# Layer 1 between attention 0 and the experts: one pass by row with float16 parts, in place of four stages

### What is the reference?

```python
# x: 8 x 512 x 128 (float32). Layer 0 gives x; layer 1:
xn = _layernorm(x)
x = x + _L1_attn_ref(xn, ...) + _L1_ffn_ref(xn, ...)

def _L1_attn_ref(hidden_states, Wq, bq, Wk, bk, Wv, bv, Wo, bo):      # 16 heads of 8, causal
    q, k, v = hidden_states @ Wq.T + bq, hidden_states @ Wk.T + bk, hidden_states @ Wv.T + bv
    ...
    scores = jnp.einsum('bhqd,bhkd->bhqk', q, k) / jnp.sqrt(jnp.float32(HD))
    scores = jnp.where(causal, -jnp.inf, scores)
    ctx = jnp.einsum('bhqk,bhkd->bhqd', jax.nn.softmax(scores, axis=-1), v)
    return ctx.transpose(0, 2, 1, 3).reshape(b, s, h) @ Wo.T + bo

def _L1_ffn_ref(x, gate_w, w1, w2, w3):                              # 8 experts, hidden 352, top 2
    scores = jax.nn.softmax(x2d @ gate_w.T, axis=1)
    top_scores, sel = jax.lax.top_k(scores, 2)
    ...
    # each chosen row, scaled by its score, through its expert e, and added back to its token
    h = jax.nn.silu(xe @ w1[e]) * (xe @ w3[e])
    out = out + h @ w2[e]
```

### Which lines change?

One stage, middle1, takes the place of norm1, route1 and prepare1. In each of its steps it norms row t, turns and projects row t - 1 and stores the parts of row t - 2, and rows are routed in batches of one or two. Each expert has a stretch of 4352 rows (PLACE) of its own in DRAM, so that a copy's place needs only the copies ahead of it; a table gives the experts stage each tile's first row, and the last rows of each stretch are zeroed when the counts are known. q and k of layer 1 are balanced by factors that setup computes from the weights, and split into two float16 parts in three slots. The core of the diff, with remarks added:

```diff
-Q_PARTS = ((0, 0, 1), (0, 1, 0, 2, 0, 1))     # layer 0 float16, layer 1 bfloat16
-K_PARTS = ((0, 1, 0), (0, 0, 1, 0, 2, 1))
+PLACE = T + ROWS                              # rows of sorted1 that each expert owns
+SPARE = TILES[1] - 2 * T // ROWS + 1
+BATCHES = ((0, 1), (1, 2), (3, 2), (5, 2), (7, 1))
+Q_PARTS = (0, 0, 1)
+K_PARTS = (0, 1, 0)
+STACK_ROWS = (SLOTS * 2 * HD, SLOTS * HD)     # 48 and 24
...
 # setup: VectorE (two powers of it on GpSimd)
+dve.tensor_tensor(squared[:, :, :], wraw[:, W_Q1:W_K1 + 1, :], wraw[:, W_Q1:W_K1 + 1, :], ALU.mult)
+dve.tensor_reduce(norms[:, 0, :], squared[:, :, :], X_AXIS, ALU.add)
+...
+pool.tensor_tensor(norms[:, 1, :], norms[:, 2, :], k.half[:, 0:2], ALU.pow)
+pool.tensor_tensor(norms[:, 0, :], norms[:, 1, :], k.half[:, 0:2], ALU.pow)
...
 # k.balance: a factor for each column of q and k
 # mix0: zero fill
-fills = [(dst, a, min(8, TILES[layer] - a)) for layer, dst in enumerate((k.sorted0, k.sorted1))
-         for a in range(0, TILES[layer], 8)]
+fills = [(k.sorted0, a, min(8, TILES[0] - a)) for a in range(0, TILES[0], 8)] + [(k.sorted1[E * PLACE:, :], 0, SPARE)]
...
-def norm1(nc, k):
-def prepare1(nc, k):
-def route1(nc, k):
-def route_and_prepare1(nc, k):
+def middle1(nc, k):                           # steps t = 0..9, no loop; row t, t - 1, t - 2 in one step
+    # VectorE, step t
+    dve.tensor_tensor(x, z_tile[:, t.phase, :, :], x, ALU.add)          # row t: sum, then ln_stats
+    if batch: choose_two(*batch)                                        # about 20 small ops, a batch of 1 or 2 rows
+    dve.tensor_tensor(parts[:, u.par, 1, :, :], vals[:, :, :], parts[:, u.par, 0, :, :], ALU.subtract)   # row t - 2
+    dve.tensor_scalar(vals[:, 0, :], ps[:, QK, :], k.col[:, C_Q1:C_Q1 + 1], k.balance[:, 0:1], ALU.add, ALU.mult)
+    if batch: shares(*batch)
+    dve.tensor_tensor(k.v_all[:, u.n, :, :], ...)                       # row t - 1
+    dve.tensor_copy(k.logits[:, here(u), :], ...)
+    if batch: rows(*batch)                                              # places = rank in the expert + e * PLACE
...
+    tables()                                                            # once, behind the last batch
+    # GpSimd, step t
+    ln_shift(pool, k, mv[:, t.par, :, :], ...)
+    if active(t, 2, B) and batch_of(t - 2): waiting += rows of that batch
+    if waiting: scatter_row(waiting.pop(0))                             # 8 indirect DMAs of 128 rows
+    # ScalarE, step t
+    act.copy(parts[:, u.par, 0, :, :], vals[:, :, :])                   # row t - 2, float16
+    act.activation(k.y[:, u.n * QT + j, :], k.x_sum[:, u.n * QT + j, :], ACT.Identity, bias=shift, scale=rstd)   # x4, row t - 1
+    if batch: act.activation(lowered[:, 0:nt, :], lowered[:, 0:nt, :], ACT.Exp)
+    act.copy(xnT[:, u.par, :], ps[:, TURN + u.par, :])
+    act.activation(vals[:, 1, :], ps[:, QK + 1, :], ACT.Identity, bias=k.balance[:, 2:3], scale=k.balance[:, 1:2])
+    if batch: act.activation(scaled[:, c, first_tile + tile, :], k.y[...], ACT.Identity, scale=share)   # x8 or x16
+    # TensorE, step t: turn row t - 1; ranks of the batch; q, k, v and gate of row t - 1
+    # SyncE: z of row t; three slots for q and three for k of row t - 2; at the end
+    for e in range(E):
+        row = sp.value_load(k.tail_row[0:1, e:e + 1], ...)
+        sp.dma_start(k.sorted1[bass.ds(row, ROWS), :]..., zeros[:, :, :])
...
 # experts1: load of a tile
-sp.dma_start(rows[:, u.phase, :, :], src[bass.ds(u.n * ROWS, ROWS), :]...)
+sp.dma_start(rows[:, u.phase, :, :], src[bass.ds(row_of(u), ROWS), :]...)   # row_of: value_load of k.tile_row
 # attend (layer 1): q and ks are float16, 24 rows loaded of each; the rest of q is set to 0 once
-eng.memset(ks[:, i, :, :], 1.0 / shift)
+eng.memset(ks[:, i, :, :], 1.0 / SHIFT)
+if layer == 1: eng.memset(q[:, i, :, :], 0.0)
-act.activation(probs[...], ps[:, PROB + side, :], ACT.Exp, scale=exp_scale)
+act.activation(probs[...], ps[:, PROB + side, :], ACT.Exp, scale=SCALE ** -2)
```

More of the change, by code:

```diff
@@ L295, in _ @@
             pool.wait_ge(base_set.sem, 33)
+            pool.wait_ge(norms_ready.sem, 1)
+            pool.tensor_tensor(norms[:, 1, :], norms[:, 2, :], k.half[:, 0:2], ALU.pow).then_inc(roots_ready.sem, 1)
+            pool.wait_ge(roots_ready.sem, 1)
+            pool.tensor_tensor(norms[:, 0, :], norms[:, 1, :], k.half[:, 0:2], ALU.pow).then_inc(roots_ready.sem, 1)
         @block.tensor
@@ L808, in _, with scatter @@
                                     ps[:, PT, 0:QT * E].rearrange("p (j e) -> p j e", j=QT)).then_inc(logits_done.sem, 1)
[L811 to L820, removed]
+def scatter(pool, k):
+    for t in range(NT):
+        done = k.scattered[0][t % 4]
+        if t >= 4:
+            pool.wait_ge(done.sem, t // 4 * 16)
+        pool.indirect_dma_start(k.sorted0, bass.IndirectOffsetOnAxis(ap=k.rank_row[:, t:t + 1], axis=0), k.y[:, t, :], None)\
@@ L839, in norm1 @@
+        share_ready, scaled_done, ranked, rows_ready = signal("share_ready"), signal("scaled_done"), signal("ranked"), signal("rows_ready")
+        counted_all, tables_ready = signal("counted_all"), signal("tables_ready")
+        zero_set, tail_out = signal("zero_set"), signal("tail_out", E, 16)
+        DEPTH = 3
+        steps = [Unit(t // 4, t % 4, 4) for t in range(B + DEPTH - 1)]
         block = ctx.enter_context(nc.Block())
         def here(u):
-            return bass.ds(u.n * QT, QT)
+            return slice(u.n * QT, (u.n + 1) * QT)
@@ L844, in _, with batch_of @@
+        def batch_of(u):
+            for n, (row, rows) in enumerate(BATCHES):
+                if u.n == row + rows - 1:
+                    return n, row * QT, rows * QT
+            return None
         @block.sync
         def _(sp):
[L846 to L851, removed]
@@ L853, in _ @@
-            in_steps(sp, B, 1, step, 4)
+            for t in steps:
+                if active(t, 0, B):
+                    if t.past(4):
+                        sp.wait_ge(summed.sem, summed.done(t - 4))
+                    sp.dma_start(z_tile[:, t.phase, :, :], k.z[t.n:t.n + 1, :, :].rearrange("b (j p) d -> p (b j) d", p=P))\
+                      .then_inc(z_in[t.phase].sem, 16)
+                if active(t, 2, B):
+                    u = t - 2
+                    for which, done in enumerate((high_done, low_done)):
+                        sp.wait_ge(done.sem, done.done(u))
+                        for side, stack in enumerate((k.q_stack1, k.k_stack1)):
+                            for slot in range(SLOTS):
+                                if (Q_PARTS, K_PARTS)[side][slot] == which:
+                                    sp.dma_start(stack[u.n, :, slot * HD:(slot + 1) * HD, :], parts[:, u.par, which, side, :])\
+                                      .then_inc(stacked[u.par].sem, 16)
@@ new lines, in _ @@
+            sp.wait_ge(zero_set.sem, 1)
+            sp.wait_ge(tables_ready.sem, 1)
+            for e in range(E):
+                row = sp.value_load(k.tail_row[0:1, e:e + 1], min_val=e * PLACE, max_val=e * PLACE + T)
+                sp.dma_start(k.sorted1[bass.ds(row, ROWS), :].rearrange("(a p) d -> p a d", p=P), zeros[:, :, :])\
+                  .then_inc(tail_out.sem, 16)
+            sp.wait_ge(tail_out.sem, tail_out.done(0))
+            for done in stacked:
+                sp.wait_ge(done.sem, done.done(B // 2 - 1))
@@ new lines, in rows @@
+            def rows(n, first_tile, nt):
+                dve.wait_ge(ranked.sem, ranked.done(n))
+                rank = ps[:, RANK, 0:nt * E].rearrange("p (w e) -> p w e", e=E)
+                these = slice(first_tile, first_tile + nt)
+                then(dve.tensor_tensor(row_of[:, :, 0:nt, :], rank.unsqueeze(1).broadcast_to([P, 2, nt, E]), hot[:, :, these, :], ALU.mult))
+                then(dve.tensor_reduce(row_f[:, :, these], row_of[:, :, 0:nt, :], X_AXIS, ALU.add))
+                dve.tensor_copy(k.rank_row[:, :].rearrange("p (c t) -> p c t", c=2)[:, :, these], row_f[:, :, these])\
+                   .then_inc(rows_ready.sem, 1)
@@ L858, in step @@
+            then(dve.tensor_scalar(weight[:, :], k.counted[:, 0:E], -1.0, float(E), ALU.mult, ALU.add))
+            then(dve.tensor_scalar(place[:, :], k.counted[:, 0:E], k.ident[:, 0:1], float(PLACE), ALU.mult, ALU.mult))
+            for t in steps:
+                batch = batch_of(t - 2) if active(t, 2, B) else None
                 if active(t, 0, B):
-                    x_tile = z_tile[:, t.phase, :, :]
+                    x = k.x_sum[:, here(t), :]
                     dve.wait_ge(z_in[t.phase].sem, (t.turn + 1) * 16)
-                    dve.tensor_tensor(x_tile, x_tile, k.x_sum[:, here(t), :], ALU.add).then_inc(summed.sem, 1)
@@ L862, in step @@
-                    ln_stats(dve, x_tile, stats, mv[:, t.par, :, :], stats_done, mv_done, t, summed)
+                    dve.tensor_tensor(x, z_tile[:, t.phase, :, :], x, ALU.add).then_inc(summed.sem, 1)
+                    if t.past(2):
```

(131 more changed lines are left out.)

346 lines of the change are left out of this document (193 added, 153 removed).

### What does the profiler show before the change?

The page is one execution under the profiler, slowest core; times in us unless marked ns, Lnnn a source line. Parts: engine busy times, 40 slices in busy tenths (PEclk is TensorE's granted clock), DMA queues, the critical chain, the costliest instruction groups (busy, mean ns, idle before and its releaser), DMA issues. The chain is left out here.

```text
span 1364.2 us, 27453 instructions
## 1 busy us (share of the span) xinstructions
PE 1009.5 (74%) x8910; PEld 659.5 (48%) x8910; DVE 822.8 (60%) x1601; ACT 673.2 (49%) x1261; POOL 564.5 (41%) x764
## 2 busy tenths in 40 slices
PE   3788646998869888888463305099998788798886
PEld 2455424777735444444151203088887344444443
DVE  2565325666579999998176304223332888878882
ACT  1365365777227777777343101022222477667675
POOL 3486373011025665656423771000000466656565
PEclk9898677999959999999755756599999599989899
DMA  5621143777522222221020423656664222222220
GB/s 158 189 61 40 39 131 105 205 206 225 173 83 72 71 76 66 74 70 48 24 60 10 145 83 110 184 166 191 193 193 139 78 70 70 71 58 73 69 60 29
DMA packets 175911, 142.18 MB, mean 104 GB/s; under 512 B 24976, under 2 KB 159680, under 8 KB 175808
## 3 DMA queue, kind: packets, MB, share of 16 engines
q1 hardware_dynamic: 167936, 127.77, 32.3%
q0 software_dynamic: 6144, 12.60, 3.0%
q10 hardware_dynamic: 1728, 0.46, 0.1%
HBM read 84.12 MB, written 54.00 MB: 101 GB/s over the span
## 5 line engine op out<-in xcount | busy, mean ns | idle before, releaser
L1970 ACT ACTIVATE attend_probs<-attend_attend_ps 128x512 f32<-128x512 f32 x640 | 353.2, 601 | 187.9 <-PE attend_attend_ps L2044 168.2
L2044 PE MATMUL attend_attend_ps<-attend_q,attend_ks 50*128 50x512 f16 (+7 forms) x1024 | 241.3, 311 | 35.5 <-ACT attend_probs L1970 27.5
L1933 POOL TENSOR_SCALAR_AFFINE_SELECT attend_probs<-attend_probs 128x512 f32<-128x512 f32 x256 | 159.0, 635 | 193.1 <-ACT attend_probs L1970 189.4
L2012 PE MATMUL attend_attend_ps<-attend_ks,attend_q 48*128 48x128 bf16 (+7 forms) x1024 | 192.4, 320 | 25.1 <-DMA attend_ks<-k_stack 16.2
L2057 PE MATMUL attend_attend_ps<-attend_probs,attend_vals 128*32 128x512 f32 (+3 forms) x2048 | 184.5, 458 | 0.0
L2139 DVE TENSOR_REDUCE attend_neg_max<-attend_attend_ps 128x2 f32<-128x1024 f32 x128 | 155.0, 1211 | 16.4 <-PE attend_attend_ps L2024 12.0
L2024 PE MATMUL attend_attend_ps<-identb,stairs 64*128 64x128 bf16 (+1 forms) x1280 | 144.8, 215 | 0.0
L2044 PEld LDWEIGHTS attend_attend_ps<-attend_q,attend_ks 50*128 50x128 f16 (+1 forms) x1024 | 70.5, 95 | 138.5 <-ACT attend_probs L1970 101.8
L2141 DVE TENSOR_REDUCE attend_neg_max<-attend_attend_ps 128x2 f32<-128x768 f32 x128 | 121.8, 952 | 21.7 <-PE attend_attend_ps L2024 20.7
L2024 PEld LDWEIGHTS attend_attend_ps<-identb,stairs 64*128 64x128 bf16 x1280 | 106.8, 101 | 18.2 <-issue 5.4
L1715 PE MATMUL experts_experts_ps<-experts_rowsT,experts_w_in 128*128 128x256 f32 (+1 forms) x468 | 110.5, 387 | 1.5 <-ACT experts_rowsT L1669 1.5
(11 more groups left out here) (299 smaller groups left out, 1921.5 us busy)
## 6 DMA issues: line engine op xcount, KB each, us to landing
experts_w_in<-in_L_ffn_w_dram SPq DMA_DIRECT2D x78, 176.0 KB, 2.4
attend_q<-q_stack SPq DMA_DIRECT2D x128, 96.0 KB
attend_ks<-k_stack SPq DMA_DIRECT2D x128, 96.0 KB
sorted<-mix_zeros SPq DMA_DIRECT2D x6, 1024.0 KB, 7.1
q_stack<-middle_parts SPq DMA_DIRECT2D x24, 256.0 KB, 3.3
k_stack<-middle_parts SPq DMA_DIRECT2D x24, 256.0 KB, 3.5
q_stack<-prepare_parts SPq DMA_DIRECT2D x48, 128.0 KB
k_stack<-prepare_parts SPq DMA_DIRECT2D x48, 128.0 KB
```

The source lines that it names most:

```text
L1933: pool.affine_select(out=block_, in_=block_, compare_op=ALU.is_ge, fill=0.0, base=0, pattern=[[0, GH], [1, P]], channel_multiplier=-1).the ...
L1970: act.activation(probs[:, u.par, 2 * c + side, :], ps[:, PROB + side, :], ACT.Exp, scale=exp_scale)\
L2012: pe.matmul(ps[:, bank + side, col:col + (qt + 1) * P], q[rows(side, KR), g, pair, qt * P:(qt + 1) * P], ks[rows(side, KR), g, pair, 0:(qt ...
L2044: mm = pe.matmul(ps[:, PROB + side, col:col + S - kt * P], ks[rows(side, KM), g, pair, kt * P:(kt + 1) * P], q[rows(side, KM), g, pair, kt ...
```

### How long did it take before?

| what | value |
|---|---|
| median of 3 runs | 1361.12 us |
| profiled execution, its own time | 1365.96 us |
| span in its trace | 1364.2 us |
| TensorE products busy | 1009.5 us (74%) |
| VectorE busy | 822.8 us (60%) |
| ScalarE busy | 673.2 us (49%) |
| GpSimd busy | 564.5 us (41%) |
| mean granted clock of TensorE | 0.87 |
| from 680 to 740 us: TensorE, VectorE, ScalarE, GpSimd busy | 26.31, 46.14, 23.64, 17.11 us of 60 |
| from 765 to 860 us: the same | 23.20, 26.06, 8.58, 46.57 us of 95 |

### What was predicted before the run?

GpSimd's own sum was taken to set the new stage's end: 684 + 138 = 822 us for the first expert tile, 62 us earlier. With the gain kept, 1361 - 62 = 1299 us, range 1272 to 1332.

### What happened to the run time?

Change in run time: -1.9%.

The changed kernel takes 1337.8 us (median of 9 runs, 1330.58 to 1343.0) against 1362.4 us before (10 runs, 1358.02 to 1369.08): a ratio of 0.981, 95% interval 0.979 to 0.984, or 24.6 us faster. The forecast of 1299 us, with a range up to 1332 us, was too low by 39 us.

What follows compares the result with a forecast made beforehand.

Steps and rivals of the forecast that it cites:

- GpSimd's queue sets the end of the new stage: New middle stage: GpSimd's own sum of work sets the end, with the first expert tile at 822 us, 62 us earlier.
- The scatters: GpSimd, new stage: 64 scatters at 0.99 us each with 0.3 us between, 83 us in all.
- the shifts of the norm: GpSimd, between scatters: eight shifts, allowed about 2 us each, 16 us.
- The waits between scatters: GpSimd, new stage: 10 us of waits, because a batch's scaled copies and route must come first.
- 29 us after the first sum, not 20: Start of the stage: about 20 us from the first stats (some 684 us) until the first batch has its places.
- 13.2 us after the last scatter, not 9: End of the stage: 9 us for landing, the end of the block and the first loads.
- That the tail behind the scatters would go: Stage between attention and experts: the change overlaps the chain, and halved stores no longer bound the tail.
- the volume of the stores: Stores of q and k parts, six slots of 128 KB each in each row: halved to three, no longer bounding the tail.
- Experts and attention do the same arithmetic, so the gain stays: Stages after the new one: same arithmetic, so the 62 us stay, 1361 - 62 = 1299 us.
- Attention 1: Layer 1 attention: half its loads, together with half the zero fill, give perhaps 3 us back.
- Setup: Start of the kernel: the norms of the weights add about 3 us.
- The way to the other side: New straight code: "issue" stalls hold up scatters in every batch, five of 20 us, ending at about 1399 us; slower 0.04.

### Why was the prediction wrong?

The direction was right, the size was not: 62 us were forecast, 24.6 us came. The main cause of the measured gain is that the stretch between the last scatter (an indirect transfer from GpSimd that takes rows to their experts) and the first expert tile fell from 58.5 to 13.2 us; the last scatter itself came 8.6 us later, counted from the stage's start, and the experts then gave back 16.8 us.

- **That GpSimd's queue sets the end of the new stage** was right: the first expert load is issued 8.7 us after the last scatter. SyncE's stores of zeros were issued until 838.4 us, 1.5 us past the last scatter (836.9 us), but in two variants of the new kernel, where they were issued 5.1 and 3.5 us ahead of its end, the first expert tile came just as long after it, 13.2 and 13.3 us. The scatters were sized well, 82 us (forecast 83); the shifts of the norm between them were oversized, five in 9.9 us in place of eight in 16.
- **The waits between scatters were the term that was mis-sized**: 10 us were allowed, 30.9 us came (16.08, 7.55 and 7.22). The first scatter came 29 us after the first sum, not 20, and the first expert tile 13.2 us after the last scatter, not 9. A batch of two rows passes VectorE, TensorE and ScalarE in turn, and the batches' first scatters came 31.5 and 30.0 us apart, while the scatters and shifts of a batch keep GpSimd for 24 us. A run with the shifts ahead of the scatters kept the waits (15.8, 8.0 and 14.2 us); with the 16 scaling operations of a batch moved from ScalarE to VectorE besides, they fell to 9.7 and 7.5 us and the ratio to before went from 0.989 to 0.972. So the earlier start bought nothing at the end of the scatters: their stretch grew from 83 to 123 us.
- **That the tail behind the scatters would go** was right, but its cause was not seen. The stalls of TensorE were read as "issue" (time in which it waits for nothing that the profile shows), and the volume of the stores was taken as the bound. In the kernel before, ScalarE and VectorE went on 10 to 22 us after the TensorE products that they waited for had ended by the trace, while GpSimd issued scatters without a pause. A pause at every eight scatters, and nothing else, brought the old kernel to 0.980 of its time, with the longest idle stretch of TensorE at 7.4 us; the loop written out left the stalls at 16 to 22 us. The changed kernel issues its first 40 scatters in eights with shifts or waits between, so it has such pauses as a by-product; the last 24 run without a pause. It also has half the stores, and a row's projections stand ahead of its scatters, as the route of a row needs the gate's logits, which TensorE computes right behind its projections: the last row was projected by 801 us, ahead of the last 24 scatters (806.2 us on). Which of these took the tail away in the changed kernel was not separated; shown is that the pause alone does it in the old one, where the stretch behind the last scatter fell to 12.7 us. Half the stores alone shortened the stage by 19.1 us and straight code alone by 11.8 us, the pause alone by 30.1 us; the three overlap, and the change's 36.7 us are not their sum.
- **"Experts and attention do the same arithmetic, so the gain stays"** is the other step that failed. The experts' loss was put at nothing and measured 16.8 us. The arithmetic is the same, but the place of a tile's rows is now read into a register of SyncE, 0.44 us by the trace, and a tile takes 4.72 us in that queue where TensorE needs 4.24. A second read put into the old kernel lengthened the experts from 177.3 to 193.6 us, as the change did (194.1 us).
- **Attention 1** was forecast to gain a part of 3 us from halved loads. It got 8.8 us shorter, and neither float16 parts nor halved loads are needed for that. With halved loads and bfloat16 in the old kernel it took 301.8 us; with only the loop of the projection stage written out, loads and type as before, 290.9 us. What goes with it is the number of instruction transfers in the stage: 30 where it took 302 to 305 us, 12 or 13 where it took 290 to 294 us. In the four traces with 30 TensorE also stopped twice for 2.7 to 3.3 us with no releaser named; in the other four it did not.
- **Setup**, forecast 3 us longer for the norms of the weights, was about 2 us longer: the next stage's first product began at 18.6 to 20.0 us in five traces of the old kernel and its variants, and at 20.5 to 21.4 us in three of the new. The 3 us that the lighter zero fill and loads were to give back don't show: the new stage began 2.4 us later, and over the eight traces the starts (678.5 to 688.6 us and 686.0 to 695.1 us) overlap.
- **The way to the other side**, stalls in every batch that end at 1399 us, did not come about. In the old kernel a pause between scatters took the stalls away; in the changed kernel the longest of this kind were waits of 1.6 to 2.9 us, of VectorE's copies of the gate's logits on TensorE.

The sum by the traces: 62 us forecast, less 28 us for the first expert tile (850.1 us, not 822), less 16.8 us in the experts, plus 8.8 us in attention 1, is 26 us, which is the difference of the two spans. The 28 us are 21 of waits, 9 ahead of the first scatter, 4 behind the last and 1 at the start, less 6 of shifts and 1 of scatters. Of the 8.8 us the forecast had at most 3, for a reason that does not hold; the rest is luck, without which the miss would have been larger.

### What carries over to other kernels?

Before work is moved to start earlier, look at what ends the stage: here the queue that started 31 us earlier ended later, because its input now came through a chain longer than its own work. Look at the queue that issues transfers as at an engine: a second register read for each tile, 0.44 us of that queue, lengthened the stage by 0.42 us a tile, as it made that queue the slower one. And try a pause in a long run of GpSimd scatters before rebuilding the stage around it; it cost 16 us of scatter time and gave 25 us of the kernel.

### What did the runs show of the hardware?

- While GpSimd issued 64 scatters back to back (0.96 us each, 0.3 us between), waits of ScalarE and VectorE on TensorE ended 10 to 22 us after the products had (a copy at 777.34 us for products that ended at 760.7, one at 823.79 for 801.4), from about 20 us after the first scatter; with a pause of 2 to 3 us at every eight, TensorE was idle for at most 7.4 us in the projections. The trace models the ends of products, but for VectorE's copy at 799.51 us, which waited for products that ended at 780.1 us, later products of TensorE had started by 781.3 us. What delays them is open. The Trainium skill ("SBUF — State Buffer", section "Who interferes with whom") has an exclusive port pair that only VectorE and GpSimd share. The trace shows a ScalarE copy out of PSUM that waited 20.24 us, and ScalarE is outside that pair, so the lock by itself doesn't explain it; no run here tells more.
- Attention 1 took 11.6 us less in the run that changed only code ahead of it, the loop of the projections written out. The old kernel's TensorE stopped twice in it, from the view of the timeline:

```profile
1193.49 0.38 PE L2044 MATMUL attend_attend_ps<-attend_q,attend_ks 50*128 50x512 bf16 x1 [3.07 <-issue]
...
1266.69 0.60 PE L2044 MATMUL attend_attend_ps<-attend_q,attend_ks 50*128 50x512 bf16 x1 [2.76 <-issue]
```

The granted clock of TensorE averaged 0.89 over the 30 us that hold each stop, so a part of them at the lower level (1.2 GHz), and 1.00 (2.4 GHz) in the stretches beside them. The three other traces with 302 to 305 us have two such stops of 2.7 to 3.3 us, the four with 290 to 294 us none. The instruction transfers of the stage in one run of 302.5 us and one of 293.7 us, from the view of DMA queues (transfers, MB, share), first before:

```profile
q8 instruction: 30, 0.49, 0.7%
```

The same row of after:

```profile
q8 instruction: 13, 0.21, 0.3%
```

These are 16 KB each (0.49 MB / 30). The Trainium skill ("Runtime: NRT & Kernel Launch", section "Instruction fetch mechanics") says that code is fetched in blocks of 16 KiB, and that a jump to a block that is not held must fetch it first. The block size agrees with the rows; that the loop's place relative to such blocks decides is a reading that fits all eight traces (30 transfers in the four with 302 to 305 us, 12 or 13 in the four with 290 to 294 us); 3 and 4 of the old kernel's 30 fall around its two stops (1180 to 1200 and 1260 to 1275 us). It was not tried by itself.
